# Gelu of an expert layer split in two operations, one for each PSUM bank, with a new order of the loop

**Profiler page.** How to read it: one execution, slowest core, us unless ns; L and a number is a source line. 1 busy time by engine, 2 the same in 40 slices (tenths; PEclk the granted TensorE clock), 3 DMA queues, 4 the chain that set the end, 5 groups by cost and what they waited for, 6 DMA issues and landing times. The chain is left out here.

```text
span 2228.8 us, 31573 instructions
## 1 busy us (share of the span) xinstructions
PE 2089.2 (94%) x9824; PEld 936.3 (42%) x9824; DVE 1490.0 (67%) x2212; ACT 1478.4 (66%) x1518; POOL 209.4 (9%) x333
## 2 busy tenths in 40 slices
PE   2568999999999999999999999999999999999997
PEld 1234444344444434444444444444444444444443
DVE  5575766958577595767759576685967668585443
ACT  2115666867667686776768666676866767676685
POOL 2010000101010010101001010000101001010000
PEclk9788999999999999999999999999999999999999
DMA  4013242332425233242423424233342423324353
GB/s 107 10 38 94 76 125 79 109 111 84 120 75 136 76 110 103 89 127 80 131 83 104 109 76 136 76 115 97 95 118 85 128 85 107 105 89 120 104 153 93
DMA packets 119700, 220.27 MB, mean 99 GB/s; under 512 B 34496, under 2 KB 64064, under 8 KB 119616
## 3 DMA queue, kind: packets, MB, share of 16 engines
q1 hardware_dynamic: 119616, 219.42, 34.0%
HBM read 164.79 MB, written 20.97 MB: 83 GB/s over the span
## 5 line engine op out<-in xcount | busy, mean ns | idle before, releaser
L584 ACT ACTIVATE g<-hp,b1t 128x1024 f32<-128x1024 f32 x1003 | 1066.5, 1113 | 455.9 <-PE hp L1155 416.9
L1155 PE MATMUL hp<-ts,w1s 128*128 128x512 f32 x2006 | 730.5, 473 | 31.2 <-ACT g L584 29.3
L1155 PEld LDWEIGHTS hp<-ts,w1s 128*128 128x128 f32 x2006 | 351.5, 189 | 402.4 <-ACT g L584 197.5
L1177 PE MATMUL rp<-g,w 128*32 128x512 f32 x4096 | 507.4, 600 | 3.8 <-DVE cw L987 2.4
L987 DVE SCALAR_TENSOR_TENSOR cw<-rp,b2t,wbs 128x512 f32<-128x512 f32 x256 | 191.5, 748 | 226.4 <-PE rp L1177 203.5
L1057 PE MATMUL mp<-s,fwk 128*128 128x512 f32 x512 | 246.4, 605 | 5.8 <-ACT c L557 2.3
L1097 PE MATMUL mp<-c,fwv 128*128 128x512 f32 x512 | 231.1, 595 | 1.2 <-ACT c L557 1.2
L991 DVE SCALAR_TENSOR_TENSOR cw<-rp,b2t,wbs 128x512 f32<-128x512 f32 x256 | 191.6, 748 | 35.9 <-PE rp L1177 23.6
L1177 PEld LDWEIGHTS rp<-g,w 128*32 128x32 f32 x4096 | 99.9, 108 | 234.7 <-issue 199.5
L1097 PEld LDWEIGHTS mp<-c,fwv 128*128 128x128 f32 x512 | 95.7, 189 | 112.2 <-issue 108.4
L1057 PEld LDWEIGHTS mp<-s,fwk 128*128 128x128 f32 x512 | 93.4, 190 | 117.0 <-issue 92.0
(11 more groups left out here) (162 smaller groups left out, 2171.1 us busy)
## 6 DMA issues: line engine op xcount, KB each, us to landing
wbs<-wd SPq DMA_DIRECT2D x1024, 128.0 KB, 2.6
ts<-c SPq DMA_DIRECT2D x512, 64.0 KB, 2.0
xt<-in_L_attn_x SPq DMA_DIRECT2D x16, 512.0 KB, 5.0
c<-in_L_attn_x SPq DMA_DIRECT2D x16, 512.0 KB, 3.8
xps<-c SPq DMA_DIRECT2D x16, 512.0 KB, 3.0
xpf<-xps SPq DMA_DIRECT2D x16, 512.0 KB, 5.3
out<-comb SPq DMA_DIRECT2D x16, 512.0 KB, 2.9
wd<-c SPq DMA_DIRECT2D x16, 256.0 KB, 2.1
```

The costliest lines, as they stand in the source:

```text
L584: sc.activation(g[:, i % GS], (hidden3[i % 3] if last else hp[i % 2])[:, :, :], ACT.Gelu, bias=b1t[:, e:e + 1]).then_inc(s["g_ok"], 1)
L1155: t = te.matmul(into[:, h, :], w1s[:, e, :], ts[:, 2 * q + h, :], start=True, stop=True)
L1177: t = te.matmul(rp[HD * j:HD * j + HD, i, :], w2[:, EG * gg + j, :], g[:, (EG * u + j) % GS, i, :], start=True, stop=True)
```

**Old kernel.**

- time, median of 3 runs: 2229.89 us (2228.57 to 2231.21)
- profiled execution, its time: 2230.55 us
- profiled execution, its span: 2228.8 us
- PE (TensorE matmul) busy: 2089.2 us, 94%
- VectorE busy: 1490.0 us, 67%
- ScalarE (ACT) busy: 1478.4 us, 66%
- of it the Gelus out of `hp` (L584): 1066.5 us, x1003, 1113 ns each
- matmuls of the first expert layer into `hp` (L1155): 730.5 us, x2006, 473 ns each
- matmuls of the second layer (L1177): 507.4 us, x4096, 600 ns each

**Computes.**

```python
bs, L_, d = x.shape                                   # H, E, K = 8 heads, 16 experts, the best 2
h = x @ Wm + bm
t = h.reshape(bs * L_ * H, HD)                        # HD = 32
logits = t @ expert_emb
w = jax.nn.softmax(logits, axis=-1)
topw, topi = jax.lax.top_k(w, K)
hmid = jax.nn.gelu(jnp.einsum('td,edi->tei', t, W1) + b1, approximate=False)   # I = 128
eo = jnp.einsum('tei,eio->teo', hmid, W2) + b2
sel = jnp.take_along_axis(eo, topi[:, :, None], axis=1)
comb = (sel * topw[:, :, None]).sum(axis=1)
out = comb.reshape(bs, L_, d) @ Wo + bo
```

**Modification.** ScalarE does the Gelu of a turn as two operations of 512 elements, one for each bank. Each bank has its own semaphore from the first layer (`l1_ps0`, `l1_ps`) and to both layers (`g_ok0`, `g_ok`). The matmul of a bank waits for the Gelu half that last read this bank, and counts up its own semaphore. The second layer's half y waits for the first Gelu halves, y_ for the second ones, and a Gelu half waits only for the second-layer half that read its part of `g`. The loop has a new order, MERGED; the orders of the fill and drain stages stay.

```diff
@@ -36,16 +36,16 @@
 TAIL = "xb q1 cb1 out z n5 fz st".split()
 
 
-MERGED = """l0 l1 e0 q1 l2 e1 cb1 e2 l3 w0 r2 e3 r2_ rr l4 l5 out e4 e5 f0 l6 z e6 l7 f0_ l8 e7 xl y0 y0_ st0 g0 f1 e8 c0 l9
-l10 e9 c0_ f1_ g1 l11 w1 y1 y1_ c1 f2 xb c1_ e10 e11 l12 l13 e12 f2_ e13 g2 l14 w2 w3 l15 e14 sm0 y2 ap0 s0 y2_
-t1 e15 at l16 c2 ct l17 y3 c2_ s1 e16 y3_ e17 c3 f3 l18 c3_ l19 f3_ e18 l20 e19 l21 d1 g3 y4 y4_ s2 e20 w4 e21
-mxk k mxv l22 e22 l23 w5 e23 k_ s3 c4 l24 l25 ke mxr y5 e24 c4_ n5 o e25 y5_ fz kv l26 w6 l27 kv1 c5 e26 dl l28
-e27 l29 e28 kv2 e29 l30 kv3 l31 e30 l32 c5_ y6 y6_ e31 e32 st gt w7 v l33 li2 e33 c6 l34 v_ l35 e34 y7 ve c6_ xf
...
-l62 l63 c13_ e62 e63 w14 y14_ li rd w15 c14 wT c14_ y15 wc ws sp1 y15_ c15 c15_ ft fl d2 mx2""".split()
+MERGED = """xl l0 e0 l1 q1 e1 w0 l2 l3 cb1 e2 r2 r2_ out e3 l4 w1 rr e4 z f0 l5 l6 e5 xb f0_ l7 e6 g0 l8 y0 y0_ e7 f1 e8 l9
+st0 l10 e9 f1_ s0 e10 l11 c0 c0_ l12 y1 y1_ c1 g1 f2 e11 l13 e12 sm0 w2 e13 l14 ap0 e14 f2_ l15 c1_ l16 y2 c2
+y2_ g2 t1 e15 w3 c2_ n5 l17 e16 at l18 d1 ct mxk y3 w4 e17 e18 y3_ c3 f3 l19 f3_ l20 e19 c3_ l21 y4 g3 y4_ e20 k
+e21 l22 e22 l23 k_ c4 mxv s1 e23 w5 ke mxr l24 e24 c4_ l25 y5 c5 y5_ s2 kv l26 w6 o e25 kv1 l27 c5_ e26 e27 fz
+l28 kv2 l29 e28 s3 dl st l30 kv3 e29 gt e30 l31 l32 y6 e31 y6_ li2 v xf l33 e32 e33 c6 l34 c6_ w7 e34 w8 v_ ve
...
+li y14 w15 rd l62 l63 y14_ wT e62 e63 c14 y15 c14_ y15_ c15 c15_ sm1 wc ft ws fl d2 mx2 sp1""".split()
 FIRST = """xl st0 sm0 ap0 t1 at ct d1 mxk mxv mxr pb0 k k_ ke v v_ ve o dl pb1 ex r r_ re ex2 pq nm y pb2 u u_ li ft sm1 fl
 d2 mx2""".split()
 FILL1 = """r2 xl st0 r2_ rr f0 f0_ sm0 ap0 g0 t1 at ct f1 f1_ g1 s0 f2 f2_ g2 f3 s1 f3_ d1 s2 g3 kv kv1 mxk s3 kv2 kv3 xf
@@ -90,7 +90,7 @@
     assert not any(heads), heads
 
 
-START = {"fin": 1, "cm_ps": 1, "ap5": 1, "l1_ps": 33, "x_out": 16, "g_ok": 2}
+START = {"fin": 1, "cm_ps": 1, "ap5": 1, "l1_ps": 33, "x_out": 16, "g_ok": 2, "g_ok0": 2}
 
 
 READ_OUT = {"t1": ("c_t", SHIFT, (2, 3)), "k": ("kvr", 3, (1, 1)), "v": ("kvr", 3, (2, 2)), "r": ("kvr", 3, (3, 3)),
@@ -226,7 +226,7 @@
         names = """w_a w_b w_c w_d prep wpre konst x_in st0 sm0 sm1 ap0 t1_ps a_t c_t d1 mix1 k_ps kvr wkv act_wkv
         u_ps f1_ps lif1 d2 mix2 r2_ps er2 fk_ps relu sq kv_ps gate
         f2_ps lif2 t4_ps y_ok xr_in xp_out xb_in pj_ps t_ok t0_ok t1_ok tl0 tl1 ts0_in ts1_in lg_ps route exps
-        wt_ps wt_ok wd_out wb0 wb1 l1_ps g_ok l2_ps0 l2_ps c_ok0 c_ok cm_ps cm_ok o_ps fin st5 sm5 ap5 x_out slow"""
+        wt_ps wt_ok wd_out wb0 wb1 l1_ps0 l1_ps g_ok0 g_ok l2_ps0 l2_ps c_ok0 c_ok cm_ps cm_ok o_ps fin st5 sm5 ap5 x_out slow"""
         s = {n: sem(n) for n in names.split()}
         block = ctx.enter_context(nc.Block())
 
@@ -488,6 +488,7 @@
         @block.scalar
         def _(act):
             sc = nc.scalar
+            act.sem_inc(s["g_ok0"], START["g_ok0"])
             act.sem_inc(s["g_ok"], START["g_ok"])
             act.wait_ge(s["w_a"], A_LOADS * 16)
             sc.activation(wneg[:, :], vecs[:, WDEC, :], ACT.Exp).then_inc(s["prep"], 1)
@@ -577,12 +578,13 @@
             def experts(m, last=False):
                 for i in range(TURNS):
                     yield f"e{i}"
-                    act.wait_ge(s["l1_ps"], START["l1_ps"] + m * TURNS + i + 1)
-                    if i >= GS and i % EG == 0:
-                        act.wait_ge(s["l2_ps"], m * UNITS + (i - GS) // EG + 1)
-                    e = i % E
-                    sc.activation(g[:, i % GS], (hidden3[i % 3] if last else hp[i % 2])[:, :, :], ACT.Gelu,
-                                  bias=b1t[:, e:e + 1]).then_inc(s["g_ok"], 1)
+                    for h in range(2):
+                        act.wait_ge(s["l1_ps" if h else "l1_ps0"], START["l1_ps"] * h + m * TURNS + i + 1)
+                        if i >= GS and i % EG == 0:
+                            act.wait_ge(s["l2_ps" if h else "l2_ps0"], m * UNITS + (i - GS) // EG + 1)
+                        e = i % E
+                        sc.activation(g[:, i % GS, h], (hidden3[i % 3] if last else hp[i % 2])[:, h, :], ACT.Gelu,
+                                      bias=b1t[:, e:e + 1]).then_inc(s["g_ok" if h else "g_ok0"], 1)
 
             def second(m):
                 yield "cb0"
@@ -1145,15 +1147,13 @@
                         pe.wait_ge(s["ts1_in"], m * HALF_TS + HALF_TS)
                     if last and i == 2:
                         pe.wait_ge(s["wt_ok"], m + 1)
-                    elif last and i > 2:
-                        pe.wait_ge(s["g_ok"], m * TURNS + i)
-                    else:
-                        pe.wait_ge(s["g_ok"], m * TURNS + i + 1)
                     into = hidden3[i % 3] if last else hp[i % 2]
                     q, e = i // E, i % E
                     for h in range(2):
+                        if not (last and i == 2):
+                            pe.wait_ge(s["g_ok" if h else "g_ok0"], m * TURNS + i + (0 if last and i > 2 else 1))
                         t = te.matmul(into[:, h, :], w1s[:, e, :], ts[:, 2 * q + h, :], start=True, stop=True)
-                    t.then_inc(s["l1_ps"], 1)
+                        t.then_inc(s["l1_ps" if h else "l1_ps0"], 1)
 
             def second(m):
 
@@ -1162,7 +1162,7 @@
                     for i in range(2):
                         if i == 0:
                             yield f"y{u}"
-                            pe.wait_ge(s["g_ok"], START["g_ok"] + m * TURNS + EG * u + EG)
+                            pe.wait_ge(s["g_ok0"], START["g_ok0"] + m * TURNS + EG * u + EG)
                             if u == 0:
                                 pe.wait_ge(s["fin"], START["fin"] + m)
                             else:
@@ -1171,6 +1171,7 @@
                                 pe.wait_ge(s["cm_ok"], m * 2 + 1)
                         else:
                             yield f"y{u}_"
+                            pe.wait_ge(s["g_ok"], START["g_ok"] + m * TURNS + EG * u + EG)
                             if u:
                                 pe.wait_ge(s["c_ok"], m * UNITS + u)
                         for j in range(EG):
```

More of the change, by code:

```diff
@@ new lines @@
+l28 kv2 l29 e28 s3 dl st l30 kv3 e29 gt e30 l31 l32 y6 e31 y6_ li2 v xf l33 e32 e33 c6 l34 c6_ w7 e34 w8 v_ ve
+l35 y7 ap3 e35 y7_ ft2 r ap4 c7 ex c7_ fl2 r_ q0 l36 re ex2 l37 cb0 pq e36 y8 y8_ l38 c8 e37 l39 e38 t4 l40 e39
+y9 c8_ y9_ l41 e40 yt e41 l42 nm pj xs e42 w9 l43 c9 c9_ l44 e43 l45 e44 y10 y l46 e45 w10 w11 l47 y10_ e46 l48
+e47 l49 e48 c10 e49 l50 pj_ e50 c10_ l51 th e51 l52 y11 w12 tl0 y11_ e52 c11 c11_ tl1 lg l53 y12 w13 l54 y12_
+e53 l55 ra e54 rb c12 u e55 sp0 u_ l56 e56 c12_ l57 y13 l58 e57 w14 rc y13_ e58 c13 l59 l60 e59 c13_ l61 e60 e61
```

**Predicted.** It took TensorE as the loop's busiest engine, with gains where it and ScalarE stop each other: 2230 - 26 (loop) + 5 (drain) = 2209 us, within 2170 to 2262 us.

**Outcome.** The edit hardly moved the run time (-0.18%).

The changed kernel took 2225.57 us (median) against 2230.07 us before, both over 14 runs; the ratio is 0.9982, with a 95% interval of 0.9974 to 0.9989. It is faster by about 4.5 us. Two of the 14 runs of the changed kernel were slow ones (2454.93 and 8170.98 us), and the ratio leaves them out. The forecast was 2209 us, 21 us less than before: the direction was right, the size was not, and the time lies inside the range. By the ratio the gain is 0.18%, which is the forecast's own middle case, within 0.2%, that it gave a chance of 0.09.

A forecast was written before the change was run, and what follows sets the result against it.

The forecast's parts named there:

- middle case: Whole kernel: the changed time lies within 0.2% of the time before, given a chance of 0.09.
- The price of one Gelu: ScalarE: two halves of 512 elements take 1.14 us for 1.01 us whole, 0.13 us more, 8.3 us a pass.
- the gain in the loop: Loop: earlier start of matmuls and Gelus saves 0.1 us on each of 19 waits, 2 us a pass, -26 us.
- ScalarE stays off the end by itself: Loop: ScalarE goes from 71% to about 77% busy and does not by itself set the end.
- PE's busy share: Loop: TensorE was taken as the busiest engine, 393 of 400 us, against 284 for ScalarE.
- Nothing for the new order: Loop: the new order of the loop was given no gain in the sum.
- The drain: Last drain stage: ScalarE is 90% busy, so about 5 us of the 8.3 us more show.
- The way to slower that the forecast named: Gelu bursts and drain: 2 us a pass lost, all 8.3 us in the drain, about 2265 us; slower 0.39.

**Why the prediction was right in direction and wrong in size.**

The main cause of the outcome: splitting each Gelu buys TensorE an earlier release of the PSUM banks and pays for it with ScalarE time in the same bursts, and the two nearly cancel. In the new order of the loop the second operation alone cost 2.41 us a pass (134.05 against 131.64 us, measured with both operations behind a common wait), and the own waits of each bank gave back 3.58 us (134.05 against 130.47 us). With the 0.61 us that the order costs by itself, a pass went from 131.03 to 130.47 us. Over the loop that is -7.8 us; the drain lost 5.0 us, the stretch ahead of the loop's first output gained 1.8 us, and 4.6 us of the profiled span were left. That the sign came out as forecast is luck: the forecast gave the gain to the split and nothing to the order, and the split in the old order is slower than no split, 2244.52 us.

- **The price of one Gelu was right.** The forecast took 0.57 us between two starts of 512 elements and 0.13 us more for each Gelu as two halves. In the trace after, ten halves ran in 5.90 us, so about 0.58 us each, and the median distance is 0.570 us. With 256 elements it is 0.356 us: by an estimate from these two, 0.84 ns an element and 0.14 us for each operation, whatever its length, and that is what a second operation costs. The Trainium skill, "ScalarE: Activation LUTs", "What ACT_TABLE_LOAD costs", has 0.833 ns an element, about 280 ns fixed with a bias from memory and about 93 ns of overlap of neighbours. The slope agrees with the trace; the fixed part from start to start would be 0.19 us, an estimate from the page's figures, and the one from the traces, for Gelus out of PSUM, is 0.14 us, which is what counts here.

- **The step that failed was the gain in the loop.** The forecast put 0.1 us on each of the 19 waits of a pass in which the first layer waits for a Gelu, 2 us a pass and 26 us in all, and gave them to the split. The loop gained 7.8 us, and only with the new order: by itself the split made a pass 0.32 us longer. Two things were wrong in the step. The wait of a weight load isn't a stop of TensorE: most of it passes while the matmul ahead still streams. Before the change these waits came to about 12.8 us a pass (39.0 us in 3.05 passes), but only 8 matmuls of the first layer a pass ended late behind their neighbour, by 3.7 us in sum (an unhindered one ends 0.232 us behind its neighbour). And after the change it is 12 matmuls and 3.6 us: the stops were cut smaller, not away. Within the first layer that is only 0.15 us of the 0.56 us that a pass got shorter. Most of the rest is where the layers change: before, once in each pass, a matmul of the first layer came 0.31 us late behind a group of the second, and soon after a group of the second layer came 0.07 us late; after the change neither does.

- **"ScalarE stays off the end by itself" was wrong.** It was read from an average of 71%, forecast as 77% and measured as 78%. But the stops lie in a few bursts, most of them behind a stretch where ScalarE has other work and loads its tables, and there it is busy with hardly a gap: 9.25 of 10 us from 1084 to 1094 us in the trace before. In the changed kernel it was busy all 9.02 us from 1048.98 to 1058 us. Timeline of ScalarE and of the first layer in such a burst, before the change (start, duration, count, idle time before):

```profile
1052.66 1.28 ACT L584 ACT_TABLE_LOAD   x1
...
1053.95 4.13 ACT L584 ACTIVATE g<-hp,b1t 128x1024 f32<-128x1024 f32 x4
1055.12 0.30 PEld L1155 LDWEIGHTS hp<-ts,w1s 128*128 128x128 f32 x2 [1.15 <-ACT g L584]
1055.12 0.73 PE L1155 MATMUL hp<-ts,w1s 128*128 128x512 f32 x2 [0.24 <-ACT g L584]
1056.12 0.30 PEld L1155 LDWEIGHTS hp<-ts,w1s 128*128 128x128 f32 x2 [0.71 <-ACT g L584]
1056.12 0.74 PE L1155 MATMUL hp<-ts,w1s 128*128 128x512 f32 x2 [0.28 <-ACT g L584]
```

The same burst in the changed kernel:

```profile
1047.68 1.28 ACT L586 ACT_TABLE_LOAD   x1
...
1048.98 5.90 ACT L586 ACTIVATE g<-hp,b1t 128x512 f32<-128x512 f32 x10
1049.85 0.19 PEld L1155 LDWEIGHTS hp<-ts,w1s 128*128 128x128 f32 x1 [0.84 <-ACT g L586]
1049.85 2.10 PE L1155 MATMUL hp<-ts,w1s 128*128 128x512 f32 x4
1050.29 0.19 PEld L1155 LDWEIGHTS hp<-ts,w1s 128*128 128x128 f32 x1 [0.26 <-ACT g L586]
1050.87 0.19 PEld L1155 LDWEIGHTS hp<-ts,w1s 128*128 128x128 f32 x1 [0.39 <-ACT g L586]
1051.45 0.19 PEld L1155 LDWEIGHTS hp<-ts,w1s 128*128 128x128 f32 x1 [0.39 <-ACT g L586]
...
1055.12 1.20 PE L1155 MATMUL hp<-ts,w1s 128*128 128x512 f32 x4
```

Before, a pair of matmuls follows each Gelu, 1.00 us from pair to pair, and PE shows idle gaps of 0.24 and 0.28 us. After, single matmuls follow the halves 0.58 us apart: four of them take 2.10 us, where four unhindered ones take 1.20 us a little later, and a pair now takes 1.16 us. The first matmul comes earlier behind the table load (0.87 us for 1.17 us), which is the release; the burst then runs slower, which is the price. With Gelus of half the length, which leave half of the hidden values out, the late ends of the first layer fell from 3.6 to 0.95 us a pass, which shows that ScalarE's rate caused most of them.

- **PE's busy share misled.** In 400 us of the loop it rose from 393.1 to 396.2 us, as if 3.1 of the 6.9 idle us had been won, about 1 us a pass; a pass got 0.56 us shorter. In the burst above, matmuls 0.58 us apart are each recorded as 0.50 us long and leave gaps of 0.08 us in the busy row, though unhindered ones end every 0.23 us. The kernel with the short Gelus was less busy (391.5 us) and faster. The Trainium skill, "Perfetto Trace Analysis", "Identifying the Most-Contended Engine", warns that the matmul busy share is no good measure of how close TensorE is to its limit. These three traces agree with the warning. The page's reason is that pipelined matmuls look smaller in the trace; in these traces they look larger, 0.47 us on average for 0.23 us from one to the next.

- **"Nothing for the new order" was a gap in the sum.** The order alone cost 0.61 us a pass (2235.37 us in all), the split alone 0.32 us (2244.52 us in all), and both together gained 0.56 us. In the old order the second operation cost 2.90 us and the release gave 2.58 us; the new one makes of that 2.41 and 3.58 us. One reason can be read off the trace of the split in the old order. It saves the two late starts where the layers change (0.38 us), but once in each pass TensorE now arrives too early at a group of the second layer and stands 0.6 us for VectorE's weighing, the wait `PE rp L1178 <- DVE cw L989: 1.7, 3, 0.6` of 400 us. In the new order that stop is gone in all passes but one. A forecast that takes the split by itself would have had to come out slower.

- **The drain was right: 5 us forecast, 5.0 us measured.** There ScalarE was 90% busy (54.1 of 60 us), and it went to 97%; 4.4 us of the 5.0 fell into the last stage, which the forecast had priced. That 5 of 8.3 us would show was put there without a working, so the exact hit is partly luck. With the Gelus of the last two chunks whole again, and all else as changed, the drain was back at 203.5 us and the kernel took 2221.51 us.

- **The way to slower that the forecast named,** bursts of Gelus in which ScalarE's 1.14 us a turn for 1.01 us holds TensorE up, is a mechanism that the runs show: the bursts do run at that rate (1.16 us for a pair of matmuls), and in the old order the price exceeds the release. It was overrated in size, 2 us a pass where the split alone lost 0.32 us, and with the new order the release wins.

- **The 1.8 us ahead of the first addition of the output bias were not forecast,** and their cause stays open. That stretch takes 319.6 us with the new order and whole Gelus, but 322.4 us with the new order, two operations and a common wait; with the old order it takes 321.9 us whole and 321.7 us split. The new order also has the step of this addition two turns earlier in the pass, so a part may only be that the mark comes earlier.

**What to carry to other kernels.**

A handover cut in two wins the time until the first part is free and pays the fixed cost of one more operation in the same burst; price both there, where the slower engine runs back to back, and not by its average load. Ask too what the released engine meets next. Before a wait is counted as a gain, measure what it delays: the distance between the ends of neighbouring matmuls, against that of an unhindered pair, shows the stops of TensorE, which the waits of weight loads overstate and the busy share hides. Keep the whole operation in stages that the dearer engine already fills, and judge a hand-written order only together with the waits that it was made for.

**What the runs showed of the hardware that was not expected.**

Halving the length of all Gelus (one run, with half of the hidden values left out), which took ScalarE from 312.6 to 233.8 us in 400 us of the loop, shortened a pass by 0.9 us only. The late ends of the first layer fell by 2.6 us, but a stop of the second layer for VectorE, 1.5 us a pass, appeared in their place. So an engine whose load was cut by a quarter gave the end less than 1%: the next engine in the line of waits was right behind it.
